# A mixture-of-experts tail whose rows are scattered unit by unit and finished in sorted order

## The diff under test

Each expert gets a stretch of its own in DRAM, large enough for all rows, so that a row's place no longer depends on the totals. A row's place is its expert's base plus the count of earlier rows of that expert, which TensorE sums for each unit from `counted`. Each unit is scattered two steps after it is computed. A row carries two more columns, its gate and its token number; padding rows carry gate 0 and an invalid token, so they are not sent. A sorted tile is loaded into one of 16 row buffers. ScalarE writes gate x bias, GpSimd adds x2, VectorE adds gate x product and takes the statistics, and after the normalise GpSimd sends each row straight to its token's place in the output with an indirect DMA. The store of sorted results, the gather, the copy of x2 that was kept and the zeroing of the packed buffer during attention are gone. The loops of the stage are unrolled. The diff, cut:

```diff
+DW = D + 2
+EXPERT_SPAN = B * N // P + 1
+EXPERT_ROWS = EXPERT_SPAN * P
+NULL_TILE = E * EXPERT_SPAN
...
-        self.x_sorted = scratch("x_sorted_scratch", (SORTED_TILES, P, D), F32)
-        self.y_sorted = scratch("y_sorted_scratch", (SORTED_TILES, P, D), F32)
+        self.x_sorted = scratch("x_sorted_scratch", (NULL_TILE + 1, P, DW), F32)
...
-                    if isinstance(g, int) and g == 0 and s == SLOTS // 2:
-                        pool.wait_ge(shift_set, 5)
-                        pool.dma_start(dram.x_sorted.rearrange("j p d -> p j d"),
-                                       zeros[:, :].unsqueeze(1).broadcast_to([P, SORTED_TILES, D])).then_inc(zeroed, 16)
...
+        X2R = 4
+        x2_row = sb("x2_row", [P, ROWS, DW], F32)
+        x2 = [x2_row[:, i * UT:(i + 1) * UT, :] for i in range(X2R)]
+        w_in = sb("w_in", [P, C, D], F32)
         x2_t = sb("x2_t", [P, C, UN], F32)
-        x2_all = sb("x2_all", [P, TILES, D], F32)
-        wp_in, w_exp_in = (x2_all[:, u * UT:(u + 1) * UT, :] for u in (UNITS - 2, UNITS - 1))
+        xs_t = [x2_t[:, i * 2:(i + 1) * 2, :].rearrange("p c n -> p (c n)").bitcast(F16)
+                .rearrange("p (r c n) -> p r c n", r=R, c=C) for i in range(2)]
...
+            (b_exp[:, :, :], ins["L0_ffn_expert_b"].partition_broadcast(P)),
...
+            sp.wait_ge(end_ready, 1)
+            for e in range(E):
+                row = sp.value_load(end_at[:, e], min_val=0, max_val=E * EXPERT_ROWS - P)
+                sp.dma_start(sorted_rows[bass.ds(row, P), :], pad[:, :]).then_inc(padded, 16)
+            def load_sorted(j):
+                tile = sp.value_load(tile_at[:, j], min_val=0, max_val=NULL_TILE)
+                sp.dma_start(x2_row[:, j % ROWS, :], dram.x_sorted[tile]).then_inc(xs_loaded[j % ROWS], 16)
+            sp.wait_ge(table_ready, 2)
+            sp.wait_ge(padded, 16 * (E + 1))
+            for i in range(X2R):
+                sp.wait_ge(scattered[i], 16 * UNITS)
+            for j in range(SORTED_TILES):
+                if j >= ROWS and j % R == 0:
+                    sp.wait_ge(sent[j % ROWS // R], 16 * R * (j // ROWS))
+                load_sorted(j)
+            for i in range(ROWS // R):
+                sp.wait_ge(sent[i], 16 * sum(j % ROWS // R == i for j in range(SORTED_TILES)))
...
+            def tokens(u):
+                if u >= X2R:
+                    pool.wait_ge(scattered[u % X2R], 16 * UT * (u // X2R))
+                pool.iota(row_unit(u)[:, :, D + 1:DW].bitcast(mybir.dt.int32), pattern=[[P, UT], [1, 1]], base=u * UN,
+                          channel_multiplier=1).then_inc(token_ready, 1)
+            def scatter(u):
+                pool.wait_ge(slot_ready, u + 1)
+                pool.wait_ge(gate_ready, u * 2 + 2)
+                pool.wait_ge(token_ready, u + 1)
+                pool.wait_ge(x2_ready, u * UT + UT)
+                for t in range(UT):
+                    pool.indirect_dma_start(sorted_rows, bass.IndirectOffsetOnAxis(ap=slot[:, u * UT + t:u * UT + t + 1], axis=0),
+                                            row_unit(u)[:, t, :], None).then_inc(scattered[u % X2R], 16)
+            def step(u):
+                if u + 1 < UNITS:
+                    add_bias(u + 1)
                     power(u + 1)
+                if u >= 2:
+                    scatter(u - 2)
+                if u + 2 < UNITS and u + 2 >= X2R:
+                    tokens(u + 2)
+            for u in range(X2R):
+                tokens(u)
             pool.wait_ge(weights_loaded, LOADED)
-            add_bias(0, 0)
+            add_bias(0)
             power(0)
-            steps(pool, step)
-            pool.wait_ge(x2_kept, UNITS)
-            pool.wait_ge(slot_ready, 1)
-            for t in range(TILES):
-                pool.indirect_dma_start(dram.x_sorted.rearrange("j p d -> (j p) d"),
-                                        bass.IndirectOffsetOnAxis(ap=slot[:, t:t + 1], axis=0),
-                                        x2_all[:, t, :], None).then_inc(scattered, 16)
-            for r in range(R):
-                pool.wait_ge(ys_stored[r], 16 * (SORTED_TILES // R))
-            def gather(t):
-                if t >= YR:
-                    pool.wait_ge(x3_added, t - YR + 1)
-                pool.indirect_dma_start(y_token[:, t % YR], None, dram.y_sorted.rearrange("j p d -> (j p) d"),
-                                        bass.IndirectOffsetOnAxis(ap=slot[:, t:t + 1], axis=0))\
-                    .then_inc(gathered[t % YR], 16)
-            for t in range(TILES):
-                gather(t)
-                if t >= YR and t % UT == UT - 1:
-                    power(UNITS + (t - YR) // UT)
-            for n in range((TILES - YR) // UT, UNITS):
-                power(UNITS + n)
+            steps(step)
+            scatter(UNITS - 2)
+            scatter(UNITS - 1)
+            def begin_row(j):
+                pool.wait_ge(bias_gated, j + 1)
+                row = y_row[:, j % ROWS, :]
+                pool.tensor_tensor(row, row, x2_row[:, j % ROWS, 0:D], ALU.add).then_inc(row_begun, 1)
+            def send(j):
+                pool.wait_ge(out_ready, j + 1)
+                token = x2_row[:, j % ROWS, D + 1:DW].bitcast(mybir.dt.uint32)
+                pool.indirect_dma_start(out_rows, bass.IndirectOffsetOnAxis(ap=token, axis=0), y_row[:, j % ROWS, :], None,
+                                        bounds_check=B * N - 1, oob_is_err=False).then_inc(sent[j % ROWS // R], 16)
+            for j in range(SORTED_TILES + 2 * R):
+                if j < SORTED_TILES:
+                    begin_row(j)
+                if j % R == R - 1 and R <= j < SORTED_TILES + R:
+                    power(UNITS + j // R - 1)
+                if j >= 2 * R:
+                    send(j - 2 * R)
...
+            def sum_before(u):
+                pe.wait_ge(onehot_ready, u + 1)
+                pe.wait_ge(count_ready, u)
+                at = ps[:, L_BANK, PLACE_COL:PLACE_COL + UT * E].rearrange("p (t e) -> p t e", e=E)
+                pe.matmul(at, before[:, :], onehot_unit[:, u], start=True, stop=False)
+                for t in range(UT - 1):
+                    pe.matmul(at[:, t + 1:UT, :], all_ones[:, :],
+                              onehot_unit[:, u, t:t + 1, :].broadcast_to([P, UT - 1 - t, E]),
+                              start=False, stop=False, skip_group_check=True)
+                for i in range(UT):
+                    last = pe.matmul(at, all_ones[:, :], counted[:, i:i + 1, :].broadcast_to([P, UT, E]),
+                                     start=False, stop=(i == UT - 1))
+                last.then_inc(place_psum, 1)
...
+            pe.wait_ge(table_ready, 2)
+            pe.wait_ge(expert_ready, E)
+            turn_sorted(0)
+            for j in range(SORTED_TILES):
+                if j + 1 < SORTED_TILES:
+                    turn_sorted(j + 1)
+                expert(j)
...
+            def sorted_high(j):
+                act.wait_ge(xst_psum, j + 1)
+                if j >= R:
+                    act.wait_ge(ys_psum, j - R + 1)
+                act.activation(xs_t[0][:, j % R], ps[:, 4 + j % R, :].rearrange("p (c n) -> p c n", c=C), ACT.Copy)\
+                    .then_inc(xsh_ready, 1)
+            def gate_bias(j):
+                e = act.value_load(expert_at[:, j], min_val=0, max_val=E - 1)
+                act.wait_ge(xs_loaded[j % ROWS], 16 * (j // ROWS + 1))
+                if j >= ROWS:
+                    act.wait_ge(sent[j % ROWS // R], 16 * R * (j // ROWS))
+                act.activation(y_row[:, j % ROWS, :], b_exp[:, e, :], ACT.Identity, scale=x2_row[:, j % ROWS, D:D + 1])\
+                    .then_inc(bias_gated, 1)
+            act.wait_ge(table_ready, 2)
+            act.wait_ge(bias_scaled, 1)
+            for j in range(SORTED_TILES + R + 2):
+                if j < SORTED_TILES:
+                    sorted_high(j)
+                    gate_bias(j)
+                if j >= R + 2 and (j - R - 2) % R == R - 1:
+                    g = (j - R - 2) // R
+                    normalise(UNITS + g, lambda t: y_row[:, (g * R + t) % ROWS, :], out_ready)
...
+            def choose_rows(u):
+                dve.wait_ge(place_psum, u + 1)
+                dve.tensor_tensor(place[:, :, :], ps[:, L_BANK, PLACE_COL:PLACE_COL + UT * E]
+                                  .rearrange("p (t e) -> p t e", e=E), onehot_unit[:, u], ALU.mult).then_inc(chosen, 1)
+                dve.tensor_tensor(counted[:, :, :], counted[:, :, :], onehot_unit[:, u], ALU.add).then_inc(count_ready, 1)
+                dve.wait_ge(chosen, u * 2 + 1)
+                dve.tensor_reduce(slot_f[:, :], place[:, :, :], AX.X, ALU.add).then_inc(chosen, 1)
+                dve.wait_ge(chosen, u * 2 + 2)
+                dve.tensor_copy(slot[:, u * UT:(u + 1) * UT], slot_f[:, :]).then_inc(slot_ready, 1)
+                dve.wait_ge(count_ready, u + 1)
+                dve.wait_ge(slot_ready, u + 1)
+            def step(u):
```

(231 more changed lines are left out.)

266 lines of the change are left out of this document (105 added, 161 removed).

## The computation

```python
x = _layernorm(x + y @ Wp + bp)              # "x2" in the kernel
xt = x.reshape(b * s, h)
probs = jax.nn.softmax(xt @ router_w + router_b, axis=-1)
gate, idx = jnp.max(probs, axis=-1), jnp.argmax(probs, axis=-1)
e_out = xt @ expert_w[idx] + expert_b[idx]   # of the chosen expert alone
x = _layernorm(x + gate[:, None] * e_out)
```

## The kernel as it stood

| | |
|---|---|
| time, median of 3 | 3405.95 us (3403.07 to 3409.41) |
| profiled execution | 3401.81 us, span 3400.2 us |
| TensorE busy | 3051.1 us (90%) |
| VectorE busy | 2094.9 us (62%) |
| ScalarE busy | 1667.3 us (49%) |
| GpSimd busy | 1823.0 us (54%) |
| mean DMA | 121 GB/s |

### Its profile

How to read it: one execution, slowest core, us unless ns; L and a number is a source line. 1 busy time by engine, 2 the same in 40 slices (tenths; PEclk the granted TensorE clock), 3 DMA queues, 4 the chain that set the end, 5 groups by cost and what they waited for, 6 DMA issues and landing times. The chain is left out here.

```text
span 3400.2 us, 60666 instructions
## 1 busy us (share of the span) xinstructions
PE 3051.1 (90%) x18229; PEld 1298.6 (38%) x18230; DVE 2094.9 (62%) x4127; ACT 1667.3 (49%) x3230; POOL 1823.0 (54%) x826
## 2 busy tenths in 40 slices
PE   6998998998998899999999999999999999587391
PEld 3444444444442333333333333333333333133150
DVE  5434433433437677787777777877777777077246
ACT  4232222222222567676666666666666676354012
POOL 2010010010004789897988889888979898632305
PEclk8999999999996999999999999999999999799695
DMA  5032032141146757544654665465547544443456
GB/s 189 25 139 83 32 142 73 44 142 61 55 155 140 211 111 155 124 103 111 149 113 99 135 134 116 104 144 124 111 102 156 126 99 94 136 153 111 161 173 210
DMA packets 208865, 411.97 MB, mean 121 GB/s; under 512 B 39103, under 2 KB 107633, under 8 KB 192562
## 3 DMA queue, kind: packets, MB, share of 16 engines
q1 hardware_dynamic: 179858, 244.67, 24.7%
q0 software_dynamic: 28704, 163.40, 21.6%
HBM read 174.92 MB, written 114.84 MB: 85 GB/s over the span
## 5 line engine op out<-in xcount | busy, mean ns | idle before, releaser
L973 POOL TENSOR_TENSOR pool_sum<-pool_sum,prob 128x2048 f32<-128x2048 f32 (+2 forms) x352 | 1429.0, 4060 | 202.2 <-ACT prob L1159 184.3
L1187 DVE TENSOR_REDUCE part_cross<-ps_max 128x1 f32<-128x400 f32 (+1 forms) x2048 | 1014.9, 565 | 291.8 <-PE ps_max L1035 288.8
L1159 ACT ACTIVATE prob<-ps_score 128x512 f32<-128x512 f32 (+4 forms) x1984 | 955.4, 572 | 419.2 <-PE ps_score L1050 317.5
L1035 PE MATMUL ps_max<-ks,qs 96*128 96x400 f16 (+5 forms) x2816 | 899.6, 341 | 26.8 <-DMA qs<-qc_scratch 15.8
L1050 PE MATMUL ps_score<-qs,ks 97*128 97x512 f16 (+4 forms) x2432 | 869.3, 368 | 36.2 <-issue 25.4
L1035 PEld LDWEIGHTS ps_max<-ks,qs 96*128 96x128 f16 x2816 | 275.8, 98 | 562.9 <-DVE part_cross L1187 291.9
L1187 DVE TENSOR_REDUCE part_self<-ps_max 128x1 f32<-128x512 f32 (+3 forms) x768 | 375.7, 548 | 118.7 <-PE ps_max L1035 81.6
L1069 PE MATMUL ps_y<-prob,vs 128*32 128x512 f32 (+4 forms) x3968 | 444.1, 561 | 0.0
L1050 PEld LDWEIGHTS ps_score<-qs,ks 97*128 97x128 f16 (+1 forms) x2432 | 240.4, 99 | 281.5 <-ACT prob L1159 101.5
L603 DVE SCALAR_TENSOR_TENSOR strips<-ps,b_heads,strips 128x512 f16<-128x512 f32 (+1 forms) x160 | 110.5, 703 | 197.3 <-ACT strips L509 197.0
L1159 ACT ACTIVATE pool_sum<-ps_score 128x512 f32<-128x512 f32 x256 | 139.9, 599 | 169.9 <-PE ps_score L1050 154.7
(11 more groups left out here) (250 smaller groups left out, 4286.2 us busy)
## 6 DMA issues: line engine op xcount, KB each, us to landing
dma_sum<-prob POOLq DMA_DIRECT2D x112, 1024.0 KB, 7.8
ks<-kc_scratch SPq DMA_DIRECT2D x51, 400.2 KB, 9.0
rec<-rec_scratch SPq DMA_DIRECT2D x256, 64.0 KB, 2.0
qs<-qc_scratch SPq DMA_DIRECT2D x102, 128.0 KB, 8.6
vs<-vc_scratch SPq DMA_DIRECT2D x17, 768.0 KB
kc_scratch<-strips SPq DMA_DIRECT2D x32, 400.2 KB, 3.0
vc_scratch<-v_out SPq DMA_DIRECT2D x48, 256.0 KB, 2.3
qs<-q_scratch SPq DMA_DIRECT2D x96, 128.0 KB, 4.8
```

The lines of the kernel that those rows point to most:

```text
L973: pool.tensor_tensor(total[0:k, :, f:BANK], total[0:k, :, f:BANK], home(s)[0:k, :, f:BANK], ALU.add)\
L1035: last = pe.matmul(bank[:, 0:n_k], qs[a][p][0:HL, c, h, t * P:(t + 1) * P], ks[a][p][0:HL, h, k0:k0 + n_k], start=True, stop=True)
L1159: act.activation(home(s)[0:k, h, f:BANK], ps_score[0:k, n % SCORES, f:BANK], ACT.Exp, scale=SCALE / WEIGHT ** 2).then_inc(prob_ready, 1)
L1187: dve.tensor_reduce(part[a][:, u, i:i + 1], bank[:, 0:n_k], AX.X, ALU.max).then_inc(max_done, 1)
```

## Expected

Attention was taken as bound by TensorE, the sorted tiles by a loop of waits through GpSimd's order. Terms -38 + 3 - 63 + 52 = -46 us gave 3360, lowered to 3354 for possible overlap, range 3318 to 3378.

## Measured

Run time went down by 0.94%.

The changed kernel takes 3373.81 us (median of 4 runs, 3372.82 to 3374.43) beside 3405.82 us before (now the median of 4): 0.9906 of it, 95% interval 0.9891 to 0.9921. It is 32 us faster, under 1% but clear of the noise; the forecast was 3354 us, 52 us less than before, with a range from 3318 to 3378.

A forecast was written before the change was run, and what follows sets the result against it.

The forecast's parts named there:

- The sorted stage's loop: Forty sorted tiles: waits through GpSimd's order make 18 us per group, 4.5 a tile, about 178 us for 125.6: plus 52.
- As much as TensorE: Sorted tiles: GpSimd's adds, sends and power take 12.1 us per four tiles, as much as TensorE.
- The stages that vanish: Last choice to sorted tiles: about 19 us for 56.7, minus 38; after the last product: 13 of 76, minus 63.
- Together plus 3: Routing units and start: ScalarE loses a 1.9 us copy per unit, others gain small work, bias loads first: plus 3.
- The attention stages stay: Attention stages: bound by TensorE and unchanged; the change acts on the last 441 us.
- some hops may overlap: Whole sum: the reason given for saying 3354 us where the terms gave 3360.

## Looking back

### Why the prediction was right, and where it was wrong

**The sorted stage's loop: right.** The forecast said that the forty sorted tiles would slow from 3.1 to 4.5 us each, since GpSimd's power of a group (1 over the standard deviation of its rows, which the normalise needs) stands behind three adds too many on GpSimd and the sends behind a late normalise. They took 181.2 us for 125.4. This is the main cause of the small gain: with the power alone moved three adds earlier the kernel took 3330.6 us, and with the normalise moved too 3324.4 us, against 3373.8, the stage 131.8 us long. The order of unchanged work costs 49 us of the stage's 55.7; the other 6 are left with the finish running beside the products.

**Its sizes: two errors that cancelled, in part by luck.** From a power's end, through the next tile's split, product and turn and the late normalise, to the first send 8.5 us were estimated and 11.5 measured (3292.90 to 3304.35 us): after an idle stretch of 4.2 us a product took 5.30 us for 2.59, its matmuls passing at the lower of the two levels, 1.2 for 2.4 GHz, and over the stage the granted clock was 0.87. From that send to the next power's end 9.5 us were estimated and 7.9 measured. An add took 1.19 us for 1.41, and only three sends stand there, not the four that the forecast named; four at its own 1.27 us, with the adds and the power, would have been 10.7 us. The groups took 18.8 us in the mean, for 18. "As much as TensorE", said of GpSimd's 12.1 us per group, was wrong: four adds of 1.19 us, four sends of 1.00 us and a power of 1.04 us are 9.8 us, beside 12.6 us of TensorE in the reordered kernel.

**The stages that vanish: nearly right.** After the last product 13 us were forecast and 16.2 measured; between the last choice and the first sorted tile 19 and 22.7. In that second stretch the eight pad writes (rows of padding for each expert's last tile), issued one after another over 9.0 us once the counts are known, and a landing of 2.64 us end last, not the scatters.

**"Together plus 3" for the routing units and the stage's start: the step that failed.** It was +23.4 us. At the start 4.7 us were lost. The first residual follows VectorE's split of the first expert's weights, which landed 22.9 us after the stage's first load, for 18.2 before. The diff puts these weights and those of the projection of y into one buffer (`w_in`), so their load was issued only once the projection's had been split, 8.5 us in for 4.5, and it took 14.5 us for 13.7 with the bias's 2 MB issued ahead. The forecast named the bias alone; no run separates the two. (GpSimd's first adds did wait 14.6 us for the bias, but ended 4.3 us ahead of the residual.) In the units the forecast called the other engines' added work small and gave its place in the order no cost. But VectorE waits for GpSimd's adds, and behind the power the adds now wait for four scatters and a landing of 5.8 us as well, so a unit took 24 us for 20.1. Writing the tokens earlier took that landing away and made the kernel slower, 3386.4 us for 3373.8: the adds then ran beside VectorE's split of an expert's weights into two float16 parts, which took 6.72 us for 2.29. With the adds held back until the split had ended the kernel took 3360.8 us. So of the 18.7 us that the units lost, 12.7 were order and collision; the last 6 us weren't separated. The place sum, 16 more matmuls a unit, is among them: TensorE was busy 18.6 us a unit in that last kernel and 16.7 in the kernel before, both at a granted clock of 1.00.

The Trainium skill, page "SBUF — State Buffer", section "SBUF: two separate sides", says that VectorE and GpSimd share a pair of ports as an exclusive lock, which a VectorE operation with two SBUF inputs needs against a GpSimd operation that reads SBUF, and that the one that comes second is blocked. In the kernel with the tokens earlier the trace agrees with that rule: the split reads two SBUF tensors, the four adds ended at 3075.73 us, and 2.29 us later is 3078.02, where the split ended at 3077.90. It didn't get in between two of the four adds, which shorter operations did in the kernel before: there the last part of the split of y, the attention output, took 1.75 us for 0.68 beside the adds and the shift behind it 1.22 us for 0.16, each held up by one add. Why the long one had to wait for all four, no run shows.

**"The attention stages stay": wrong.** They ended 11.9 us earlier. The kernel before wrote 10 MB of zeros to the packed buffer during the softmax attention, a transfer of 32.6 us that cost TensorE 12 us of work between 1100 and 1200 us. With the zeros put back alone the kernel took 3387.1 us for 3373.8. The diff removed this write and the forecast gave it nothing, because it was looked for in the expert stage only.

The terms summed to -46 us and measured -27.4 between the two profiled executions: start and units missed by 20, the sorted and the vanishing stages together by 10, and the attention gave 12 back. The 6 us more that were taken off because some hops may overlap had no ground, as none in the loop did. That the time lies within the forecast's range, which ended at 3378 us, is luck: with the attention as slow as it was before, which is what the forecast took it to be, the kernel took 3387.1 us.

### What to carry to other kernels

When work moves under a stage that is full, write down one period of each engine's order and follow the loop through it: if that is longer than the busiest engine's work, the order sets the time and not the amount, and here moving two operations three tiles earlier was worth 49 us, more than the whole change. Before taking a wait away, look at what the released instructions will run beside: two passes of VectorE and GpSimd that meet can cost more than the wait did. The bulk write that nothing in its stage waited for was paid in the stage where it ran, so look for such a write there.

### What the runs showed of the hardware

- A VectorE operation of 2.29 us, begun 0.36 us after the first of four back-to-back GpSimd adds of 1.2 us each, ended 6.72 us later: it was held until the last of them was through. Operations of 0.68 and 0.16 us, met by such adds in the kernel before, took 1.75 and 1.22 us and got in between two adds.
- The scatter of 128 rows landed in 2.7 us (median) in the kernel before, where nothing but the scatters was moving, and in 6.6 us in a unit where two loads of 1 MB were under way.
- In the sorted stage TensorE stood idle for 4.2 us in every group but the first ones, and ran the next product in 4.4 to 5.3 us for 2.59, from the lower of its two clock levels. With these idle stretches gone the stage's granted clock rose from 0.87 to 0.97, and that is part of what the reordering gave.
